# Attention and mixture-of-experts block: loads, gate products and value products of the front in another order

## The edit

x is loaded by two transfers that ScalarE's queue issues at its start, and no longer by SyncE between the two context halves. The shared expert's weights WSG and WSD are issued behind the slot zeros. On TensorE the first gate product stands ahead of the first attend and the second behind it, the third value product behind the second gate, and the fourth behind the second attend; the third value product waits for the first gate's relu, whose PSUM bank it takes. ScalarE reads the results in the order relu 0, relu 1, normalise 0, affine 0, value 2, value 3, normalise 1.

```diff
--- before.py
+++ after.py
@@ -222,9 +222,6 @@
 
         @block.sync
         def _(sp):
-            def x_in(half):
-                sp.dma_start(X[:, 4 * half:4 * half + 4, :], x[:, 4 * half:4 * half + 4, :]).then_inc(ld[f"x{half}"], 16)
-
             def ctx_in(half):
                 cols = slice(half * HALF, (half + 1) * HALF)
                 sp.dma_start(CT[:, :, cols], ctxT[:, :, cols]).then_inc(ld[f"ctx{half}"], 16)
@@ -232,8 +229,6 @@
             sp.dma_start(WH, Wh).then_inc(ld["wh"], 16)
             sp.dma_start(IDN, cst[:, 0:128]).then_inc(ld["idn"], 16)
             ctx_in(0)
-            x_in(0)
-            x_in(1)
             ctx_in(1)
             sp.dma_start(CST[:, 128:512], cst[:, 128:512]).then_inc(ld["cst"], 16)
             sp.dma_start(WGT[:], wg).then_inc(ld["wg"], 16)
@@ -241,12 +236,11 @@
             sp.dma_start(GAM[:], gam).then_inc(ld["gb"], 16)
             sp.dma_start(BET[:], bet).then_inc(ld["gb"], 16)
             sp.dma_start(GWT[:], gw).then_inc(ld["gw"], 16)
-            sp.dma_start(WSG[:], wsg).then_inc(ld["wsg"], 16)
-            sp.dma_start(WSD[:], wsd).then_inc(ld["wsd"], 16)
-
             sp.wait_ge(s_xinit, 1)
             sp.dma_start(xs[0:128 * E, :].rearrange("(p k r) c -> p k (r c)", p=128, r=ZROWS),
                          ZROW.unsqueeze(1).to_broadcast([128, E // ZROWS, ZROWS * ROW])).then_inc(s_xinit, 16)
+            sp.dma_start(WSG[:], wsg).then_inc(ld["wsg"], 16)
+            sp.dma_start(WSD[:], wsd).then_inc(ld["wsd"], 16)
             sp.wait_ge(s_const, 1)
             for j in range(2):
                 sp.dma_start(acc[j][N:N + 128, :], ZERO[:, 0:D]).then_inc(s_init, 16)
@@ -453,6 +447,8 @@
                                                 bias=BET[:, k:k + 1], scale=GAM[:, k:k + 1])
                 last.then_inc(s_zg, 1)
 
+            for half in range(2):
+                act.dma_start(X[:, 4 * half:4 * half + 4, :], x[:, 4 * half:4 * half + 4, :]).then_inc(ld[f"x{half}"], 16)
             act.wait_ge(s_wt, 1)
             nc.scalar.copy(WHT, PS[:, 0, 0:256].rearrange("p (h e) -> p h e", h=H)).then_inc(s_wtc, 1)
             act.wait_ge(s_ww, 1)
@@ -467,13 +463,13 @@
                 act.wait_ge(s_xt, g + 1)
                 nc.scalar.copy(XNT[:, :, g * 256:(g + 1) * 256],
                                PS[:, X_BANK[g], :].rearrange("p (k n) -> p k n", k=KD)).then_inc(s_xta, 1)
+            relu_gate(0)
+            relu_gate(1)
+            normalise(0)
+            act.wait_ge(ld["gb"], 32)
+            affine(0)
             value(2)
             value(3)
-            relu_gate(0)
-            normalise(0)
-            relu_gate(1)
-            act.wait_ge(ld["gb"], 32)
-            affine(0)
             normalise(1)
             for i in range(STEPS):
                 if 0 <= i - 1 < B:
@@ -879,7 +875,8 @@
                 mm(PS[:, P_BANK[j], :], WW[:, j % 2, :], CT[:, j % 2, (j // 2) * HALF:(j // 2 + 1) * HALF],
                    start=True, stop=True).then_inc(s_p, 1)
 
-            def value(g):
+            def value(g, gates=0):
+                ge(pe, s_wrc, gates)
                 for h in range(H):
                     for b in range(2):
                         last = mm(PS[:, V_BANK[g], (h * 2 + b) * 128:(h * 2 + b + 1) * 128],
@@ -944,17 +941,16 @@
             scores(0)
             pe.wait_ge(s_xtd, 2)
             scores(1).then_inc(s_sc, 1)
-            value(2)
-            value(3)
+            pe.wait_ge(ld["wg"], 16)
+            gate(0)
             pe.wait_ge(s_a, 1)
             pe.wait_ge(s_vc, 2)
             attend(0)
-            pe.wait_ge(ld["wg"], 16)
-            pe.wait_ge(s_vc, 3)
-            gate(0)
             gate(1)
+            value(2, 1)
             z_rows(0)
             attend(1)
+            value(3)
             pe.wait_ge(s_vc, 4)
             pe.wait_ge(ld["wo"], 16)
             for i in range(STEPS):
```

## What the kernel has to compute

```python
# x, ctx: (8, 128, 256); two heads of 128; decay masks Dn (2, 128, 128)
xn = layernorm(x)
Q, K, V = xh @ Wh, kh @ Wh, vh @ Wh            # xh from xn, kh = vh = ctx, by head
A = max(abs(sum_b(Q @ K.T / sqrt(128) * Dn)), 1)   # summed over the batch
O = A @ V                                      # by batch and head
Y = (O - mean) / sqrt(var + 1e-3) * gamma + beta
x = x + (relu(xn @ wg_w) * Y) @ wo_w
h = layernorm(x)                               # 1024 rows
scores = softmax(h @ gate_w.T); top 6 of 64 experts, weights renormalised
routed = sum over the 6 experts: w * (silu(g) * u) @ w_down[e].T,  g, u = h @ w_gate_up[e].T
shared = (silu(sg) * su) @ ws_down.T           # hidden size 352
out = x + routed + shared
```

## Where the time went without the edit

| | before |
|---|---|
| median of 3 runs | 345.05 us (343.75 to 345.78) |
| profiled execution, its time | 346.09 us |
| profiled execution, span | 344.3 us |
| granted TensorE clock, mean | 0.901 of full |
| PE busy | 281.9 us (82%) |
| POOL busy | 184.5 us (54%) |
| DVE busy | 149.9 us (44%) |
| ACT busy | 123.4 us (36%) |
| q1 (loads and zeros) | 59.34 MB, 46.7% of 16 engines |

### One profiled run, no edit

One profiled execution on the slowest core, in us unless ns is written; L12 is line 12 of the kernel. 1 busy time (PEld: TensorE's weight loads), 2 busy tenths in 40 slices (PEclk: granted clock), 3 DMA queues, 4 the chain that ended last, 5 costly groups with the idle time before them and its releaser, 6 DMA issues.

```text
span 344.3 us, 5893 instructions
## 1 busy us (share of the span) xinstructions
PE 281.9 (82%) x1276; PEld 205.3 (60%) x1276; DVE 149.9 (44%) x502; ACT 123.4 (36%) x313; POOL 184.5 (54%) x162
## 2 busy tenths in 40 slices
PE   7998754949859899999999999999959999985000
PEld 5675443838637557777777777777737776653000
DVE  2826863747743603453434343333323334332026
ACT  2425525434432414344444444343413433332000
POOL 7202475774746403565656666565625658878200
PEclk9999895987958969999999999999989999999555
DMA  6999999992323345999999999999969975555793
GB/s 201 388 426 428 378 379 387 384 342 90 139 80 112 111 130 125 319 322 334 327 312 326 332 329 329 331 328 314 332 197 226 329 156 78 94 80 87 172 352 136
DMA packets 48153, 88.13 MB, mean 256 GB/s; under 512 B 6637, under 2 KB 32318, under 8 KB 47094
## 3 DMA queue, kind: packets, MB, share of 16 engines
q1 hardware_dynamic: 24837, 59.34, 46.7%
q0 software_dynamic: 12912, 17.40, 26.1%
q10 hardware_dynamic: 10368, 11.01, 9.6%
HBM read 57.19 MB, written 30.54 MB: 255 GB/s over the span
## 4 chain that ended last, share of the span: by engine, by line
PE 58%; issue 10%; DMA 10%; DVE 8%; POOL 4%; ACT 3%; another core or an unknown queue 2%; SPq 2%; DVEq 1%; POOLq 0%; ACTq 0%
PE PS L1044 21%; PE PS L1066 8%; PE PS L1067 8%; PE PS L1040 4%; DMA XN<-acc 3%; DMA x_slots<-XP,SLOT 3%; PE PS L1021 2%; POOL x_slots L374 2%; PE PS L1060 2%; PE PS L1061 2%; PE PS L1032 2%; DMA VXG<-x_slots,XIR 2%; DMA out_rows<-PT,IDR 1%; PE PS L885 1%
## 5 line engine op out<-in xcount | busy, mean ns | idle before, releaser
L1044 PE MATMUL PS<-WA,XT 128*128 128x352 f32 x284 | 108.5, 465 | 0.3 <-ACT XT L528 0.3
L397 POOL DMA_INDIRECT acc<-PT,IDR x52 | 81.0, 1559 | 43.7 <-ACT PT L556 39.3
L804 DVE COPY ATT<-PS 128x256 f32<-128x256 f32 x70 | 29.7, 424 | 78.5 <-PE PS L1061 72.7
L374 POOL DMA_INDIRECT x_slots<-XP,SLOT x48 | 47.3, 986 | 28.1 <-DVE SLOT L718 14.3
L1044 PEld LDWEIGHTS PS<-WA,XT 128*128 128x128 f32 x284 | 48.8, 193 | 4.6 <-issue 0.5
L534 ACT ACTIVATE SG<-PS 128x176 f32<-128x176 f32 x71 | 22.6, 318 | 74.3 <-PE PS L1044 67.1
L397 POOL DMA_INDIRECT out_rows<-PT,IDR x18 | 28.1, 1560 | 36.5 <-ACT PT L556 35.6
L1066 PE MATMUL PS<-WA,ATT 128*128 128x256 f32 x140 | 42.1, 383 | 4.1 <-DVE ATT L804 4.1
L1067 PE MATMUL PS<-WB,ATT 128*128 128x256 f32 x140 | 42.0, 382 | 0.0
L793 DVE SCALAR_TENSOR_TENSOR AC<-SG,VXG,PS 128x176 f32<-128x176 f32 x71 | 28.2, 397 | 28.3 <-ACT SG L534 24.9
L528 ACT COPY XT<-PS 128x256 f32<-128x256 f32 x73 | 27.1, 373 | 26.1 <-issue 15.8
(11 more groups left out here) (137 smaller groups left out, 334.7 us busy)
## 6 DMA issues: line engine op xcount, KB each, us to landing
WA<-in_wa SPq DMA_DIRECT2D x71, 480.0 KB
x_slots<-WA SPq DMA_DIRECT2D x1, 8704.0 KB, 29.5
VXG<-x_slots ACTq DMA_DIRECT2D x64, 136.0 KB
WB<-in_wb SPq DMA_DIRECT2D x71, 48.0 KB
acc<-ZERO SPq DMA_DIRECT2D x2, 1152.0 KB
CT<-in_ctxT SPq DMA_DIRECT2D x2, 512.0 KB, 5.9
X<-in_x SPq DMA_DIRECT2D x2, 512.0 KB, 6.2
out_rows<-X SPq DMA_DIRECT2D x8, 128.0 KB
```

The source lines that it names most:

```text
L374: pool.indirect_dma_start(xs, bass.IndirectOffsetOnAxis(ap=SLOT[:, k, j:j + 1], axis=0), XP[:, k % 2, j, :], None).then_inc(s_tsc[k % 2], 16)
L397: pool.indirect_dma_start(acc[u % NACC], bass.IndirectOffsetOnAxis(ap=IDR[:, u:u + 1], axis=0), YS[:, u % YR, :], None, compute_op=ALU.add ...
L804: v.tensor_copy(ATT[:, u % 2, :, :], PS[:, 4 + u % 2, 0:256].rearrange("p (c n) -> p c n", c=2)).then_inc(s_atc, 1)
L1044: return mm(PS[:, 2 + w % 2, 0:SF], XT[:, w % 2, k, :], WA[:, w % R * WROW + k * SF:w % R * WROW + (k + 1) * SF], start=(k == 0), stop=(k ...
```

## Measured

The kernel now needs 0.79% more time.

The changed kernel is slower: the median of 42 runs is 346.91 us against 344.71 us of 42 runs of the kernel before, and the ratio is 1.0079 (95% interval 1.0059 to 1.0099), that is about 2.7 us. The ratio compares only runs within 1.5% of the fastest of their kernel, while the medians take in all runs, and both profiled executions lie just above that bound. The profiled execution of the changed kernel has a span of 347.0 us.

What follows compares the result with a forecast made beforehand. The front was taken as bound by TensorE from the first context half's landing, then by transfers. 1.2 - 0.2 + 0.6 gave 1.6 us later at the first scatter; about half returning left 0.8 us net: 345.8 us, range 343.6 to 348.2.

Steps and rivals of the forecast that it cites:

- its own earlier arrival saves little: Front: x was not awaited long, so landing earlier saves about 0.2 us.
- The delay was put at 1.2 us: Front: the context, sharing the DMA engines with x, lands 1.2 us later.
- the sum up to the first scatter, 1.6 us: Front up to the first scatter: 1.2 - 0.2 + 0.6 = 1.6 us later.
- first term: Start of the front: the context's later landing, 1.2 us in the sum up to the first scatter.
- the fourth value product and its copy ahead of the output projection: Before the output projection: a value product (0.9 us) and its copy (0.59 us) add about 0.6 us.
- a gain of the gates' tail: Gates on TensorE: the first gate fills the wait for the scores' clamp, shortening the tail by about 0.3 us.
- the shared weights can wait: Loads behind the slot zeros: these weights are first used after 46 us.
- 2 to 3 us were forecast: Slot zeros: with 1.06 MB of weights and two issues fewer ahead, they land 2 to 3 us sooner.
- the return of half of the delay on the way to the loop: From the first scatter on, scatters and landings, same bytes begun sooner, return about half: 0.8 us net.
- The forecast of 0.8 us: Whole kernel: 0.8 us net slower after the return, 345.8 us.
- the largest chance, 0.45 for within half a per cent: Whole kernel: 0.45 for within 0.5%, beside 0.25 for faster and 0.30 for slower.
- the stated range: Whole kernel's time: 343.6 to 348.2 us.

## Afterwards

### Why the prediction named the right load and the wrong size

The main cause: x, loaded from ScalarE's queue beside the first loads, makes Wh, the identity and the first context half land later, and TensorE, which nothing else holds up at that point, begins its front later. The first values start at 8.57 us instead of 6.20 us. With x alone put back between the context halves, and the rest of the change kept, they start at 6.58 us and the time is 0.9988 of the kernel before (0.9951 to 1.0024), against 1.0079 (1.0059 to 1.0099) for the whole change.

- That x would no longer let the context have the engines to itself, and that its own earlier arrival saves little, was right. The delay was put at 1.2 us, the low end of what half to all of 0.5 MB takes at 229 GB/s (2.3 us for all). It was 2.37 us. The step counted bytes of x beside the context alone; but Wh and the identity, 0.20 MB ahead of the context in SyncE's queue, already took until about 6 us instead of 3 us, while 1.01 MB of x passed. Packets of x carried 3.7 KB and those of SyncE's queue 0.7 KB. This fits the Trainium skill, "DMA: Bandwidth & Descriptors", section "Queues, rings and completion order", by which each DMA engine takes turns between the queues packet by packet; a packet there is a group of descriptors, and that the trace's packets are the same isn't shown. It also fits the Trainium skill, "Trainium Kernel Development and Optimization", section "Key Constraints", by which transfers of all queues share the same DMA engines and issuing from several saves only the time to issue: here the first work on x came 2.69 us sooner (5.54 against 8.23 us), and the first values 2.37 us later. That turns are the whole of it isn't shown: with half of x on ScalarE's queue that half had passed by 5 us, SyncE's queue alone then kept the DMA engines busy for 57% of the next microsecond, and the first values still began at 8.88 us.
- The prediction left out Wh and the identity, which SyncE issues at 0.71 and 1.15 us, with x now issued at 0.72 us. The identity's first use moved from 3.33 to 6.18 us, and TensorE stood still for 2.81 us there. In the profiled run the context landed at 8.53 us, just when TensorE's own products of Wh ended, so either would have set the start. With x still on ScalarE's queue but held until the identity had landed, the first values began at 6.87 us, but ScalarE's copy of the transposed Wh and x itself came late, the scores began at 18.21 us (15.80 us before), and the time was 1.0108 of before.
- Not seen at all: how much of the delay reaches the scores depends on when TensorE passes from its lower to its upper level (1.2 and 2.4 GHz). Of the 2.37 us the trace of the whole change kept 1.11 us at the score products, as its first four products over 512 columns took 1.88 us and those of before 2.91 us; with x alone moved they took 3.52 us, and 3.14 us of delay arrived at the scores. So that the sum up to the first scatter, 1.6 us, lies near the 1.36 us of the profiled run is luck: a first term of half the size was made up for by a gain of 1.03 us that no term held. In four traces with all of x beside the first loads the first scatter comes at 41.41 us (the whole change), 41.78 us (the same with the old order of gate and value products), 42.88 us (the change with TensorE kept busy) and 43.15 us (x alone moved), on average 2.2 us behind the 40.1 us of the two kernels with x on SyncE's queue; the new order of gate and value products is worth 0.28 us of it in the two that keep it (the whole change, and the one with TensorE kept busy).
- For the fourth value product and its copy ahead of the output projection 0.6 us were put into the sum, and 0.3 us were named as a gain of the gates' tail beside it without entering the sum. Together the two came to 0.28 us: the output projection began 12.09 us behind the scores, before it was 11.81 us, and with the old order put back 11.81 us again.
- That the slot numbers, and not the zeros written into the slots, release the first scatter, and that the shared weights can wait, was right: the zeros landed 3.9 us sooner (2 to 3 us were forecast) and the first scatter was still released by the slot numbers; with x put back, the later shared weights and the new order together cost nothing that could be measured (0.9988).
- The step that failed most is the return of half of the delay on the way to the loop. In the profiled run a return did come: ScalarE's copy for the fifth block began 1.19 us later than before (75.10 against 73.91 us), that for the seventh at the same time (91.50 against 91.56 us), and the count of the tiles, made from the router's choices, came 0.48 us later. It did not last: the loop began 3.36 us later, after ScalarE had waited 4.56 and 2.07 us near 115 us. In four other traces, those with the old order, with x held, with TensorE kept busy and with half of x, that count came 3.4 to 5.4 us later than before, so no return was left by then. Over all seven traces with a change, the time from the first scatter to the loop lies between 83.2 and 90.0 us, with 87.98 us before, and it is no shorter in those whose scatter comes late, with the exception of one (83.2 us, x alone moved). The forecast of 0.8 us, and with it the largest chance, 0.45 for within half a per cent, therefore was too small; the time was inside the stated range.

Left open: the trace does not name what ScalarE waited for near 115 us. Such waits behind 105 us stand in the traces of five of the six kernels that load x from ScalarE's queue, and in neither of the two that load it from SyncE's. So an effect of the two issues in ScalarE's own program, and not of the landings beside them, remains a rival for part of the cost that no run set apart. But the sixth, with half of x on that queue, has no such wait and takes 1.0105 of before, and with x alone moved the waits were there (4.0 and 2.5 us) and the loop began 1.7 us sooner than before, so they aren't a constant part of the cost. Open too is the size of each part: x alone moved measured only 1.0041 (0.9986 to 1.0096), and the whole change with the old order 1.0019 (0.9974 to 1.0065), and both intervals hold zero cost, while the four kernels with x, or half of it, on ScalarE's queue and the new order took 1.0059 to 1.0108. The new order may thus cost something only together with the late context; no run decides it.

### What to carry to other kernels

When a load is moved to another queue to overlap with the first ones, look at what else lies in the queue that was first. Here 0.2 MB at the head of the longest chain took until about 6 us instead of 3 us, and total GB/s in the window rose (273 against 229) while the engine that sets the time stood still. Ask when the moved load is first used; here the first work on x came 4.9 us after the first use of the identity (8.23 against 3.33 us). A front delayed by a microsecond or two comes back only if the path behind it has a slack that the trace shows as far as the loop, so don't count a return that no row carries.

### What the hardware showed that was not expected

- Two queues passed nearly the same number of packets (270 and 273) in the same 4 us, with a fivefold difference in bytes. The transfers themselves consist of equally many packets (288 and 288), and from one microsecond to the next the counts differ.
- Half of x on the second queue delayed the first values as much as all of it (8.88 and 8.57 us), and from 5 to 6 us, with that half passed, the DMA engines were busy for only 57% of the time.
- The granted clock of a stretch can read 1.00 while TensorE works at its lower level (3.52 us for four passes that take 1.88 us later); after a standstill of 1.1 us it read 0.67 and 0.50. So the duration of one shape is the surer sign.
